# Attention on one Trainium2 core: the values of an odd step issued in front of the pair sums of the next even step

## The chip, the cores and the metric

The program runs on one core of a Trainium2 chip. The metric is the device time of one execution in microseconds (us); lower is better. Times of a run come from plain executions, and one further execution was taken by the hardware profiler. TensorE multiplies (PE in the rows, PEld for its weight loads), VectorE is DVE, ScalarE is ACT, GpSimd is POOL, SyncE (SP) issues most transfers.

## The reference, cut to what matters

Attention with rotary positions and a causal mask over x of (2, 2048, 1024), 32 heads of 32 on 8 key heads, then a layer norm, a block-wise feed-forward part, and a second layer norm, all float32:

```python
scores = jnp.einsum('bhqd,bhkd->bhqk', q, k) / math.sqrt(HEAD_DIM)
scores = jnp.where(causal[None, None, :, :], scores, jnp.float32(-1e+20))
attn = jax.nn.softmax(scores, axis=-1)
out = jnp.einsum('bhqk,bhkd->bhqd', attn, v)
```

The change touches only the order in which this part is issued.

## The kernel before

The program has stages one after the other: the projection of q, k and v (`project`), attention (`attend`), then the output projection, the norms and the feed-forward part. The change is in `attend`.

`attend` works through 16 groups p (2 batches x 8 key heads), each with the 4 query heads that share a key head. The 2048 queries are cut into 4 chunks c of 512 columns, and chunk c meets key tiles kt = 0 to 4c+3 of 128 rows. One (c, kt) is a step: 4 + 8 + 12 + 16 = 40 to a group, 640 in all, numbered x from 0 on through all groups. The last four steps of a chunk are diagonal: of their 512 query columns 512, 384, 256 and 128 count. Every chunk has an even number of steps, so its first step is even and its last is odd.

For step x the engines do this:

- TensorE, `scores(x, j)`: four matmuls, one a head, keys against queries into `ps_s`, three banks in turn. Each waits until the exponential three before it has read its bank (`exp_done`).
- ScalarE, `exps(x)`: four exponentials from `ps_s` to `probs`, a ring of five steps. They wait for the values of step x-5 (`pv_done`) and for the pair additions up to there (`added`).
- GpSimd, `mask(x)` on diagonal steps (zeroes in `probs`, signals `masked`), and in odd steps `add_pair(x)`: `probs` of steps x-1 and x added into `pairs`, two halves of two heads.
- TensorE, `values(x)`: four matmuls with 32 output columns each, side by side in the array, `probs` against `v_st`, summed over a chunk in `ps_o`. They wait for `exp_done`, on diagonal steps for `masked`, and at a chunk's start for `o_copied`.
- ScalarE, `copy_o`: when a chunk's values are complete, `ps_o` is copied out. In ScalarE's queue it stands behind the exponentials of the step two past the chunk's last (an odd step) and ahead of those of the next.
- TensorE, `pair_sums(x)` for odd x: four 32-column matmuls of `pairs` with ones into a bank of `ps_m`; VectorE's `sums_of` adds them to `l_sb`.

Beside that run the units: one unit is a matmul of 128 queries with up to 512 keys into `ps_m`, whose largest entry per query VectorE takes (L741, on the diagonal L737). They prepare the maxima 20 steps ahead (`LEAD`), so the last 20 steps have none. Units and pair sums share the four banks of `ps_m` (`MB`) in one common order of turns; each matmul waits until VectorE has read the bank four turns before (`m_used`). A table fixed ahead of the run (`FIRST`) deals four units to a step on average, more where TensorE has more columns to do.

Before the change TensorE issues in step x: each of the four scores with its share of units behind it, then the values of step x-2 (`LAG`), then, in even steps, the sums of the pair (x-4, x-3) (`SUM_LAG`). Each engine's program is written out in order; only semaphores join them. In the profile a value or sum matmul shows as two instructions, so a step's four are a group of x8 there, and x4 in the orders shown below.

Of the kernel before, what the change touches and what calls it, by code (L numbers as in the profile page):

```python
# [349 lines left out]
TOTAL = NQ * NSTEP  # L350
# [8 lines left out]
LAG = 2  # L359
# [82 lines left out]
def units_at(x):  # L442

    return range(FIRST[x], FIRST[x + 1]) if x < TOTAL else range(0)
# [25 lines left out]
def place(x):  # L470
    p, step = divmod(x, NSTEP)
    c, kt = STEPS[step]
    return p, c, kt, max(kt * P - c * CH, 0)


def ends_chunk(x):
    return 0 <= x < TOTAL and x % NSTEP + 1 in CHUNK_END
# [17 lines left out]
def attend(nc, qk_halves, v_keys, identity, w_o, perm, count, wo_hi, wo_lo, att_o, att_l, inv_parts, places):  # L495
    with ExitStack() as ctx:
# [62 lines left out]
        def diagonals_to(x):  # L559

            p, step = divmod(x, NSTEP)
            return p * NDIAG + sum(kt * P >= c * CH for c, kt in STEPS[:step + 1])

        @block.sync
        def _(sp):
# [20 lines left out]
            def store_o(x):  # L586
                p, c, _, _ = place(x)
                b, g = divmod(p, KV)
                n = p * CPB + c
                sp.wait_ge(o_copied, n + 1)  # L590
                sp.dma_start(att_o[b, g * GRP:(g + 1) * GRP, :, c * CH:(c + 1) * CH].rearrange("h d t -> (h d) t"),
                             o_sb[:, n % 2, :]).then_inc(o_stored[n % 2], DMA)

            def store_l(x):
                p, c, _, _ = place(x)
                b, g = divmod(p, KV)
                n = p * CPB + c
                sp.wait_ge(m_used, SUMS_TURN[x] + 1 + MB)
                sp.dma_start(att_l[b, g * GRP:(g + 1) * GRP, c * CH:(c + 1) * CH], l_sb[0:P:HD, n % 2, :]).then_inc(l_stored[n % 2], DMA)
# [82 lines left out]
        def _(pool):  # L682
# [17 lines left out]
            def add_pair(x):  # L700

                _, c, kt, off = place(x)
                first = place(x - 1)[3]
                pool.wait_ge(exp_done, GRP * (x + 1))
                if kt * P >= c * CH:
                    pool.wait_ge(masked, diagonals_to(x))
                if x >= 5:
                    pool.wait_ge(m_ready, SUMS_TURN[x - 4] + 1)
                if first < off:
                    pool.tensor_copy(pairs[:, x // 2 % 2, :, first:off], probs[:, (x - 1) % RING, :, first:off])  # L710
                for i in range(2):
                    heads = slice(2 * i, 2 * i + 2)
                    pool.tensor_tensor(pairs[:, x // 2 % 2, heads, off:CH], probs[:, (x - 1) % RING, heads, off:CH],  # L713
                                       probs[:, x % RING, heads, off:CH], ALU.add).then_inc(added, 1)
# [82 lines left out]
        @block.tensor  # L797
        def _(pe):
            def unit(n):
                p, one = UNITS[n]  # L800
                bank = UNIT_TURN[n] % MB
                pe.wait_ge(m_used, UNIT_TURN[n] + 1)
                if one[0] == "rows":
                    if n < EARLY:
                        pe.wait_ge(ident_in, DMA)
                    pe.wait_ge(max_found, p * CPB + one[1] + 1)
                    pe.transpose(ps_m[0:GRP * TPC, bank, 0:P], neg_max[:, :, :].rearrange("p j t -> p (j t)"),
                                 ident[:, :]).then_inc(m_ready, 1)
                else:
                    j, t, g = one  # L810
                    c = t // TPC
                    if (j, t % TPC, g) == (0, 0, 0):
                        pe.wait_ge(q_loaded[c], (p + 1) * Q_LOADS * DMA)
                        if c == 0:
                            pe.wait_ge(kv_loaded[p % 2], (p // 2 + 1) * KV_LOADS * DMA)
                    w = min(CH, (t + 1) * P - g * CH)
                    pe.matmul(ps_m[:, bank, 0:w], q_st[0:ROWS, c, j, t % TPC * P:(t % TPC + 1) * P],  # L817
                              k_st[0:ROWS, p % 2, g * CH:g * CH + w], start=True, stop=True).then_inc(m_ready, 1)

            def scores(x, j):  # L820
                p, c, kt, off = place(x)
                n = x * GRP + j
                if j == 0 and kt == 0:
                    pe.wait_ge(rows_loaded, (p * CPB + c + 1) * ROW_LOADS * DMA)
                if n >= SB:
                    pe.wait_ge(exp_done, n - SB + 1)
                pe.matmul(ps_s[:, n % SB, off:CH], k_st[0:ROWS + 2, p % 2, kt * P:(kt + 1) * P],  # L827
                          q_st[0:ROWS + 2, c, j, off:CH], start=True, stop=True).then_inc(s_ready, 1)

            def values(x):  # L830
                p, c, kt, off = place(x)
                if kt == 0 and x:
                    pe.wait_ge(o_copied, p * CPB + c)
                pe.wait_ge(exp_done, GRP * (x + 1))
                if kt * P >= c * CH:
                    pe.wait_ge(masked, diagonals_to(x))
                for j in range(GRP):
                    ins = pe.matmul(ps_o[j * HD:(j + 1) * HD, off:CH], v_st[:, p % 2, kt, :], probs[:, x % RING, j, off:CH],  # L838
                                    start=(kt == 0), stop=ends_chunk(x), skip_group_check=True)
                ins.then_inc(pv_done, 1)  # L840

            def pair_sums(x):
                off, turn = place(x - 1)[3], SUMS_TURN[x]
                pe.wait_ge(m_used, turn + 1)
                pe.wait_ge(added, 2 * (x // 2 + 1))
                for j in range(GRP):
                    ins = pe.matmul(ps_m[j * HD:(j + 1) * HD, turn % MB, off:CH], ones[:, :], pairs[:, x // 2 % 2, j, off:CH],  # L847
                                    start=True, stop=True, skip_group_check=True)
                ins.then_inc(m_ready, 1)

            pe.wait_ge(ones_ready, 1)
            pe.wait_ge(causal_ready, 3)
            for n in range(EARLY):
                unit(n)
            for x in range(TOTAL + SUM_LAG):
                ns = units_at(x)
                done = 0
                for j in range(GRP if x < TOTAL else 0):
                    scores(x, j)
                    upto = -(-len(ns) * (j + 1) // GRP)  # L860
                    for n in ns[done:upto]:
                        unit(n)
                    done = upto
                if 0 <= x - LAG < TOTAL:
                    values(x - LAG)
                if x - SUM_LAG + 1 in SUMS_TURN:
                    pair_sums(x - SUM_LAG + 1)

# [681 lines left out]
```

## Time and profile before

| | us |
|---|---|
| median of 3 runs | 3381.06 |
| lowest, highest | 3379.17, 3383.29 |
| the profiled execution, its own time | 3372.86 |
| its span, first to last instruction | 3371.1 |
| attention stage, first score to last value | 581 to 2620 |

Busy over the whole span: TensorE 96%, VectorE 69%, GpSimd 62%, ScalarE 48%. The time to predict is the median of plain runs, so a sum made from the profiled execution is carried over to it. In a timeline row the first number is the start, the second the length; a matmul's length includes its way through the array, so the starts of two neighbours, not their lengths, tell how fast the engine goes.

### The profile page before, as it was taken

How to read it: one execution, taken by the hardware profiler on the slowest of the kernel's cores; microseconds unless marked ns; L12 is line 12 of the kernel's file. 1: busy time of each engine (PE TensorE's matmuls, PEld its weight loads, DVE VectorE, ACT ScalarE, POOL GpSimd, SP SyncE). 2: the span in 40 equal slices, each digit the busy share in tenths (PEclk: the TensorE clock that was granted, in tenths of full speed). 3: DMA queues.
4: the chain of work that ended last, by engine and by line, in shares of the span. 5: the costliest groups of instructions: out<-in, count | busy, mean ns of one | idle time of the engine just before them, and what ended most of it. 6: DMA issues, size and time to landing. Idle time of an engine off the chain costs nothing. (4 is left out here: it accounts for less than half of the span.)

```text
span 3371.1 us, 51150 instructions
## 1 busy us (share of the span) xinstructions
PE 3226.2 (96%) x18554; PEld 1941.7 (58%) x18554; DVE 2319.1 (69%) x4766; ACT 1601.8 (48%) x3017; POOL 2085.2 (62%) x1455
## 2 busy tenths in 40 slices
PE   8999997999999999999999999999998899995996
PEld 7888885555555555555555555555553688862442
DVE  4323223988888888888888888888885466653885
ACT  3111110565566565566566566566566121214873
POOL 2444443577776776776776776776777255642775
PEclk9999997999999999999999999999999899997998
DMA  5443444010110110120110210210202433414231
GB/s 176 147 126 122 125 119 127 27 52 27 52 52 27 52 52 27 52 52 27 54 50 27 57 47 27 61 44 25 61 21 70 154 123 133 154 50 150 101 125 75
DMA packets 158635, 256.65 MB, mean 76 GB/s; under 512 B 46672, under 2 KB 55120, under 8 KB 156592
## 3 DMA queue, kind: packets, MB, share of 16 engines
q1 hardware_dynamic: 147888, 219.81, 21.2%
q0 software_dynamic: 10496, 33.57, 2.6%
q8 instruction: 149, 2.44, 0.3%
q14 instruction: 102, 0.84, 0.1%
HBM read 153.71 MB, written 98.57 MB: 75 GB/s over the span
## 5 line engine op out<-in xcount | busy, mean ns | idle before, releaser
L663 ACT ACTIVATE probs<-ps_s 128x512 f32<-128x512 f32 (+3 forms) x2560 | 1196.6, 542 | 841.6 <-PE ps_s L827 678.1
L713 POOL TENSOR_TENSOR pairs<-probs 128x1024 f32<-128x1024 f32 (+2 forms) x640 | 1231.6, 1945 | 436.2 <-ACT probs L663 388.1
L741 DVE TENSOR_REDUCE part_max<-ps_m 128x1 f32<-128x512 f32 x1536 | 1000.0, 684 | 81.8 <-PE ps_m L817 81.7
L827 PE MATMUL ps_s<-q_st,k_st 98*128 98x512 f32 (+3 forms) x2560 | 988.2, 399 | 10.7 <-ACT probs L663 6.8
L817 PE MATMUL ps_m<-k_st,q_st 96*128 96x512 f32 (+3 forms) x2560 | 905.7, 377 | 23.9 <-DMA q_st<-qk_halves 20.6
L827 PEld LDWEIGHTS ps_s<-q_st,k_st 98*128 98x128 f32 x2560 | 484.0, 190 | 559.2 <-ACT probs L663 258.4
L838 PE MATMUL ps_o<-probs,v_st 128*32 128x512 f32 (+3 forms) x5120 | 602.4, 542 | 1.9 <-POOL probs L697 1.9
L737 DVE CUSTOM_DVE_ANT_0 ps_m<-ps_m,causal 128x128 f32<-128x128 f32 (+3 forms) x1024 | 496.0, 498 | 126.2 <-PE ps_m L817 123.5
L817 PEld LDWEIGHTS ps_m<-k_st,q_st 96*128 96x128 f32 x2560 | 490.3, 193 | 111.9 <-issue 20.8
L847 PE MATMUL ps_m<-pairs,ones 128*32 128x512 f32 (+1 forms) x2560 | 306.5, 551 | 1.0 <-POOL pairs L713 1.0
L291 DVE SCALAR_TENSOR_TENSOR prod<-ps_qk,bqk,trig 128x512 f32<-128x512 f32 x160 | 109.0, 743 | 264.5 <-PE ps_qk L323 144.4
L323 PE MATMUL ps_qk<-x_hi,w_hi 128*128 128x512 f32 x640 | 250.4, 391 | 12.5 <-DVE x_lo L266 8.9
L774 DVE TENSOR_TENSOR l_sb<-ps_m,l_sb 128x512 f32<-128x512 f32 (+1 forms) x256 | 159.9, 625 | 142.8 <-PE ps_m L847 142.7
L235 ACT ACTIVATE halves<-prod 128x1024 fp32r<-128x1024 f32 x40 | 42.4, 1061 | 448.3 <-DMA qk_halves<-halves 297.2
L323 PE MATMUL ps_qk<-x_lo,w_hi 128*128 128x512 f32 x640 | 250.0, 391 | 0.0
L323 PE MATMUL ps_qk<-x_hi,w_lo 128*128 128x512 f32 x640 | 249.9, 390 | 0.0
L697 POOL TENSOR_SCALAR_AFFINE_SELECT probs<-probs 128x512 f32<-128x512 f32 x256 | 161.3, 641 | 128.9 <-ACT probs L663 128.8
L1235 PE MATMUL ps<-a_hi,wo_hi 128*128 128x512 f32 x512 | 206.2, 403 | 1.5 <-DVE a_lo L1183 1.5
L245 POOL TENSOR_TENSOR prod<-prod 128x512 f32<-128x512 f32 x40 | 76.2, 1905 | 205.2 <-DVE prod L291 205.2
L838 PEld LDWEIGHTS ps_o<-probs,v_st 128*32 128x32 f32 x5120 | 101.3, 108 | 173.5 <-ACT probs L663 128.6
L1235 PE MATMUL ps<-a_hi,wo_lo 128*128 128x512 f32 x512 | 200.8, 392 | 0.0
L1235 PE MATMUL ps<-a_lo,wo_hi 128*128 128x512 f32 x512 | 200.8, 392 | 0.0
(96 smaller groups left out, 3469.9 us busy)
## 6 DMA issues: line engine op xcount, KB each, us to landing
qk_halves<-halves SPq DMA_DIRECT2D x160, 256.0 KB
q_st<-qk_halves SPq DMA_DIRECT2D x64, 512.0 KB, 4.7
q_st<-qk_halves SPq DMA_DIRECT2D x64, 256.0 KB, 3.4
att_o<-o_sb SPq DMA_DIRECT2D x64, 256.0 KB, 2.4
z<-x_chunks SPq DMA_DIRECT2D x8, 2048.0 KB, 13.5
x<-x SPq DMA_DIRECT2D x32, 512.0 KB, 7.1
x_in<-x_chunks SPq DMA_DIRECT2D x7, 2048.0 KB, 11.8
att<-att_o SPq DMA_DIRECT2D x7, 2048.0 KB, 8.6
```

Source lines behind the costliest of these rows:

```text
L323: ins = pe.matmul(ps_qk[:, j % 2 if u == 0 else (j + QK_PAIRS) % 2, part, :], w[:, k, cols], x[:, u, k, :], start=(i == 0), stop=(i == len ...
L663: act.activation(probs[:, x % RING, j, off:CH], ps_s[:, n % SB, off:CH], ACT.Exp, scale=HD ** -0.5).then_inc(exp_done, 1)
L697: pool.affine_select(out=diagonal, in_=diagonal, compare_op=ALU.is_ge, fill=0.0, base=0, pattern=[[0, GRP], [1, P]], channel_multiplier=-1 ...
L713: pool.tensor_tensor(pairs[:, x // 2 % 2, heads, off:CH], probs[:, (x - 1) % RING, heads, off:CH], probs[:, x % RING, heads, off:CH], ALU. ...
L737: dve.tensor_tensor_reduce(ps_m[:, bank, 0:w], ps_m[:, bank, 0:w], causal[:, CH - w:CH], 1.0, LOWEST, ALU.add, ALU.max, part_max[:, j, t, ...
L741: dve.tensor_reduce(part_max[:, j, t, g:g + 1], ps_m[:, bank, 0:w], AX.X, ALU.max).then_inc(m_used, 1)
L774: dve.tensor_tensor(total, ps_m[:, turn % MB, off:CH], total, ALU.add).then_inc(m_used, 1)
L817: pe.matmul(ps_m[:, bank, 0:w], q_st[0:ROWS, c, j, t % TPC * P:(t % TPC + 1) * P], k_st[0:ROWS, p % 2, g * CH:g * CH + w], start=True, sto ...
L827: pe.matmul(ps_s[:, n % SB, off:CH], k_st[0:ROWS + 2, p % 2, kt * P:(kt + 1) * P], q_st[0:ROWS + 2, c, j, off:CH], start=True, stop=True). ...
L838: ins = pe.matmul(ps_o[j * HD:(j + 1) * HD, off:CH], v_st[:, p % 2, kt, :], probs[:, x % RING, j, off:CH], start=(kt == 0), stop=ends_chun ...
L847: ins = pe.matmul(ps_m[j * HD:(j + 1) * HD, turn % MB, off:CH], ones[:, :], pairs[:, x // 2 % 2, j, off:CH], start=True, stop=True, skip_g ...
L1235: ins = pe.matmul(ps[:, m % 4, :], w[:, k, m * P:(m + 1) * P], a[:, k, :], start=(k == 0 and i == 0), stop=(k == KT - 1 and i == 2))
```

## The change

TensorE no longer issues the values of step x-2 at the end of every step x. At the end of an odd step it issues none and goes from the last unit to the first score of the next step. At the end of an even step x it issues the values of x-2 and x-1, and then, as before, the sums of the pair (x-4, x-3). So the values of even steps stay where they were in relation to the scores, and those of odd steps come one step sooner. The programs of the other engines, the dealing of units, the buffers and banks are as before.

```diff
@@ -861,8 +861,10 @@
                     for n in ns[done:upto]:
                         unit(n)
                     done = upto
-                if 0 <= x - LAG < TOTAL:
-                    values(x - LAG)
+                if x % 2 == 0:
+                    for y in (x - 2, x - 1):
+                        if 0 <= y < TOTAL:
+                            values(y)
                 if x - SUM_LAG + 1 in SUMS_TURN:
                     pair_sums(x - SUM_LAG + 1)
```

TensorE, end of an odd step and the whole even step behind it, in a chunk's middle (scores `ps_s`, units `ps_m<-k_st,q_st`, values `ps_o`, sums `ps_m<-pairs`). Before:

```order
L817 MATMUL ps_m<-k_st,q_st 128x512
L838 MATMUL ps_o<-probs,v_st 32x512 x4
L827 MATMUL ps_s<-q_st,k_st 128x512
L817 MATMUL ps_m<-k_st,q_st 128x512 x2
L827 MATMUL ps_s<-q_st,k_st 128x512
L817 MATMUL ps_m<-k_st,q_st 128x256
L827 MATMUL ps_s<-q_st,k_st 128x512
L817 MATMUL ps_m<-k_st,q_st 128x512
L827 MATMUL ps_s<-q_st,k_st 128x512
L817 MATMUL ps_m<-k_st,q_st 128x512
L838 MATMUL ps_o<-probs,v_st 32x512 x4
L847 MATMUL ps_m<-pairs,ones 32x512 x4
```

And of the changed kernel, at the same place:

```order
L817 MATMUL ps_m<-k_st,q_st 128x512
L827 MATMUL ps_s<-q_st,k_st 128x512
L817 MATMUL ps_m<-k_st,q_st 128x512 x2
L827 MATMUL ps_s<-q_st,k_st 128x512
L817 MATMUL ps_m<-k_st,q_st 128x256
L827 MATMUL ps_s<-q_st,k_st 128x512
L817 MATMUL ps_m<-k_st,q_st 128x512
L827 MATMUL ps_s<-q_st,k_st 128x512
L817 MATMUL ps_m<-k_st,q_st 128x512
L838 MATMUL ps_o<-probs,v_st 32x512 x8
L847 MATMUL ps_m<-pairs,ones 32x512 x4
```

The group of values between the two steps is gone, and a second one stands behind that at the even step's end, ahead of the sums.

TensorE, from the end of the second step of a chunk (odd) to the end of the third, where ScalarE copies the previous chunk's `ps_o` in between. Before:

```order
L827 MATMUL ps_s<-q_st,k_st 128x512
L838 MATMUL ps_o<-probs,v_st 32x128 x4
L827 MATMUL ps_s<-q_st,k_st 128x512
L817 MATMUL ps_m<-k_st,q_st 128x512 x2
L827 MATMUL ps_s<-q_st,k_st 128x512
L817 MATMUL ps_m<-k_st,q_st 128x512
L827 MATMUL ps_s<-q_st,k_st 128x512
L817 MATMUL ps_m<-k_st,q_st 128x128
L827 MATMUL ps_s<-q_st,k_st 128x512
L817 MATMUL ps_m<-k_st,q_st 128x512
L838 MATMUL ps_o<-probs,v_st 32x512 x4
L847 MATMUL ps_m<-pairs,ones 32x256 x4
```

And of the changed kernel:

```order
L827 MATMUL ps_s<-q_st,k_st 128x512 x2
L817 MATMUL ps_m<-k_st,q_st 128x512 x2
L827 MATMUL ps_s<-q_st,k_st 128x512
L817 MATMUL ps_m<-k_st,q_st 128x512
L827 MATMUL ps_s<-q_st,k_st 128x512
L817 MATMUL ps_m<-k_st,q_st 128x128
L827 MATMUL ps_s<-q_st,k_st 128x512
L817 MATMUL ps_m<-k_st,q_st 128x512
L838 MATMUL ps_o<-probs,v_st 32x512 x8
L847 MATMUL ps_m<-pairs,ones 32x256 x4
```

The 128-column values are the last ones of the previous chunk; they now stand at the end of the chunk's first step, and the two steps' scores follow each other directly.

## Rows read from the trace of the kernel before

**Rows 1.** Busy time by stretch: length, PE, PEld, DVE, ACT, POOL, clock, DMA.
```profile
690.00:1280.00 590.00, 589.30 (x3777) 308.25 (x3776) 486.44 (x1192) 356.79 (x771) 427.29 (x302) 1.00 0.16 45
2560.00:2600.00 40.00, 35.24 (x199) 12.74 (x195) 21.33 (x17) 27.87 (x54) 29.43 (x18) 0.91 0.20 64
```

**Rows 2.** Lines' own view: count, ns min/median/max, first and last start.
```profile
L827 PE MATMUL ps_s<-q_st,k_st x2560: 220/396/794, 581.4 to 2615.6; 98*128 98x512 f32 x139, 98*128 98x384 f32 x20, 98*128 98x128 f32 x19, 98*128 98x256 f32 x19
...
L671 ACT ACTIVATE o_sb<-ps_o x64: 597/632/633, 612.9 to 2620.4; 128x512 f32<-128x512 f32 x64
```

**Rows 3.** Timeline of TensorE, a pair of full steps: start, length, instruction, count.
```profile
1504.79 0.50 PE L827 MATMUL ps_s<-q_st,k_st 98*128 98x512 f32 x1
1505.13 0.40 PE L817 MATMUL ps_m<-k_st,q_st 96*128 96x512 f32 x1
1505.37 0.40 PE L827 MATMUL ps_s<-q_st,k_st 98*128 98x512 f32 x1
...
1506.42 0.40 PE L817 MATMUL ps_m<-k_st,q_st 96*128 96x512 f32 x1
1506.75 1.07 PE L838 MATMUL ps_o<-probs,v_st 128*32 128x512 f32 x8
1507.75 0.50 PE L827 MATMUL ps_s<-q_st,k_st 98*128 98x512 f32 x1
1508.09 0.63 PE L817 MATMUL ps_m<-k_st,q_st 96*128 96x512 f32 x2
...
1509.61 0.39 PE L817 MATMUL ps_m<-k_st,q_st 96*128 96x512 f32 x1
1509.93 1.06 PE L838 MATMUL ps_o<-probs,v_st 128*32 128x512 f32 x8
1510.81 1.04 PE L847 MATMUL ps_m<-pairs,ones 128*32 128x512 f32 x8
```

**Rows 4.** Timeline of ScalarE, the same pair, exponentials of the odd step.
```profile
1505.41 2.06 ACT L663 ACTIVATE probs<-ps_s 128x512 f32<-128x512 f32 x4 [1.29 <-PE ps_s L827]
```

**Rows 5.** Timeline of TensorE, at two chunk borders of the same group.
```profile
1609.57 0.33 PE L827 MATMUL ps_s<-q_st,k_st 98*128 98x128 f32 x1
...
1610.63 0.85 PE L838 MATMUL ps_o<-probs,v_st 128*32 128x384 f32 x8
...
1623.61 0.64 PE L838 MATMUL ps_o<-probs,v_st 128*32 128x256 f32 x8
...
1626.76 0.43 PE L838 MATMUL ps_o<-probs,v_st 128*32 128x128 f32 x8
...
1628.76 0.50 PE L827 MATMUL ps_s<-q_st,k_st 98*128 98x512 f32 x1
```

**Rows 6.** Timeline of ScalarE, at the copy of `ps_o`.
```profile
1625.66 2.06 ACT L663 ACTIVATE probs<-ps_s 128x512 f32<-128x512 f32 x4 [1.32 <-PE ps_s L827]
1627.59 0.63 ACT L671 ACTIVATE o_sb<-ps_o 128x512 f32<-128x512 f32 x1
1628.06 2.12 ACT L663 ACTIVATE probs<-ps_s 128x512 f32<-128x512 f32 x4
```

**Rows 7.** Timeline of VectorE, start of the pair of rows 3.
```profile
1504.93 0.42 DVE L774 TENSOR_TENSOR l_sb<-ps_m,l_sb 128x256 f32<-128x256 f32 x1 [0.40 <-PE ps_m L847]
1505.57 1.29 DVE L741 TENSOR_REDUCE part_max<-ps_m 128x1 f32<-128x512 f32 x2 [0.21 <-PE ps_m L817]
```

**Rows 8.** Groups by shape: busy us, mean ns of one, idle before.
```profile
L663 ACT ACTIVATE probs<-ps_s 128x512 f32<-128x512 f32 x1792 | 943.4, 607 | 552.0 <-PE ps_s L827 446.2 <-POOL pairs L713 102.3
```

**Rows 9.** Timeline of TensorE in the last 20 steps; in brackets idle time and releaser.
```profile
2555.45 0.50 PE L827 MATMUL ps_s<-q_st,k_st 98*128 98x512 f32 x1 [0.30 <-ACT probs L663]
2555.87 1.07 PE L838 MATMUL ps_o<-probs,v_st 128*32 128x512 f32 x8
```

**Rows 10.** Timeline of ScalarE, the same step.
```profile
2554.80 2.06 ACT L663 ACTIVATE probs<-ps_s 128x512 f32<-128x512 f32 x4 [2.72 <-PE ps_s L827]
```

**Rows 11.** Timeline of GpSimd, masks of two steps of chunk 0.
```profile
1622.09 1.23 POOL L697 TENSOR_SCALAR_AFFINE_SELECT probs<-probs 128x512 f32<-128x512 f32 x2
```

## The prediction

> **What bounds the kernel now.** The window table comes first [rows 1]: in the attention stage TensorE is busy 589.3 of 590 us at full clock, VectorE 486 (82%), GpSimd 427 (72%), ScalarE 357 (60%). A busy matmul is no proof that TensorE streams at its peak, since one takes 0.40 us and the next starts 0.23 us later, so TensorE's timeline is read next, by starts. The stage runs from 581 to 2621 us, and 2560 scores at four to a step make 640 steps, of 3.19 us, 6.4 to a pair (odd step, then even step) [rows 2].
>
> In an undisturbed pair [rows 3] the starts follow a fixed pitch: score to maximum unit 0.23 or 0.24 us, unit to score the same (512 columns). Three intervals are longer, all at the borders between full-width matmuls (k_st, q_st) and the 32-column ones (values, sums):
> - going in: from the last full matmul to the values 0.33 and 0.32 (1506.42 to 1506.75, 1509.61 to 1509.93), against 0.235: 0.09;
> - going out: values of 512 columns followed by scores take 1.00 (1506.75 to 1507.75), and followed by sums 0.88 (1509.93 to 1510.81), though the weights change there as well: 0.11 to 0.12;
> - after going out: the first score to its follower 0.34 (1507.75 to 1508.09, 1504.79 to 1505.13), against 0.235: 0.10.
>
> A visit to the 32-column matmuls so costs 0.30 us beyond its columns. There are two visits in a pair before. Read over the whole stage, the three intervals hardly vary: 178 values-to-score intervals of 512 columns lie between 0.99 and 1.00, 238 values-to-sums between 0.88 and 0.89, 291 unit-to-values have a median of 0.32 (the pairs shown stand for them).
>
> **The change part by part.** Nothing is added or taken away: the same 5120 value matmuls and 2560 sum matmuls. The values of odd steps move forward, from the end of the next odd step to the end of the even step before it, behind those of their even neighbour and before the sums. So the visit at the end of each odd step goes: 320 visits x 0.30 = 96 us if TensorE sets the pace everywhere. What takes from this:
>
> (a) *The last 20 steps.* From 2551 on there are no units beside the scores, and a step's last score waits for ScalarE (idle 0.30 at 2555.45 [rows 9]). A gap of TensorE is no loss there. Ten pairs: 3 us not gained. The longer gap (two values and the sums, 2.8 us) outlasts the three full score banks (1.5 us of exponentials), but ScalarE then comes to a stretch that it limits anyway: before, a step's score part is 0.62 + 0.74 + 0.33 = 1.69 (first exponential, the score that it frees, the way to the values; the terms are those of (c)) and a pair takes 2 x 1.69 + 1.00 + 1.86 = 6.2; after, the eighth score comes at 0.62 + 4 x 0.49 + 0.74 = 3.3, the end of the stretch at 3.6, and with 2 x 0.88 + 0.98 that is 6.4. Up to 0.2 x 10 = 2 us lost; between +5 and -3 us if the clock is granted otherwise (it is 0.91 there [rows 1]). I take 2.
>
> (b) *Pairs with a copy.* ScalarE copies ps_o once a chunk, 64 times, after the exponentials of the odd step two past the chunk's end [rows 2, 6]. Before: exponentials 1625.66 to 1627.72, copy at 1627.59, the next exponentials at 1628.06; the fourth score of the even step, whose bank the first of these frees, starts at 1628.76, 0.70 behind [rows 5]. ScalarE's times here don't hang on the values (they start at 1626.76 and end at 1627.19, before the copy). After the change TensorE arrives 0.5 earlier (0.35 for values of 128 columns with the way out, and 0.1 on either side), and still waits for the exponential that starts at 1628.06: the fourth score, and with it the values, come when they came before. Gain nought in 63 pairs (one copy is in the tail): 19 us not gained. The 15 of them ahead of chunk 0 have narrow scores and the same order on ScalarE. Bounds: 0 to 0.15 a pair, the latter if that last score comes 0.1 earlier and the unit behind it overlaps; I take 0.
>
> That leaves 320 - 10 - 63 = 247 pairs x 0.30 = 74 us.
>
> (c) *Score banks in the other pairs.* Two steps of scores now follow each other with no values between, over three banks. ScalarE's four exponentials of 512 take 2.06 together, one alone 0.607 [rows 8], so one starts every 0.49 [rows 4]; the first starts 0.62 after the stretch begins (1504.79, 1505.41); a score can start about 0.74 after the start of the exponential that frees its bank (tail: exponential 2554.80, score effective 2555.54, that is 0.33 ahead of the values at 2555.87 [rows 9, 10]). So score 5 of the stretch (first of the even step) can start at 0.62 + 0.49 + 0.74 = 1.85, score 8 at 0.62 + 4 x 0.49 + 0.74 = 3.32. Natural times in the pair of [rows 3]: 1506.75 - 0.09 - 1504.79 = 1.87, and, since score 8 stands 0.23 ahead of the unit at 1509.61, 1509.38 - 1504.79 - 1.00 - 0.09 - 0.10 = 3.40. Both pass, by 0.02 and 0.08. Where the odd step has three units of 512 and not four, it is 0.1 late, in some 15 of these pairs. In pairs that begin with 128-column scores (1609.57 to 1610.63 [rows 5]) the fifth is free of its own work at 0.97, and its bank at 0.70 + 0.28 + 0.15 = 1.13: 0.15 x 60 = 9 us. In all 11; between 0 and 0.15 x 247 = 37.
>
> (d) *Maxima banks.* VectorE reads four banks in turn, units and sums. In the pair of [rows 3] it starts the sums 0.14 after the stretch begins, then a 512-wide unit every 0.60 (two take 1.29, one 0.69) [rows 7], and narrower ones in 0.2 to 0.5. With nine units: first unit done at 1.38, fifth at 3.39, ninth at 5.5. The ninth matmul needs the fifth read (3.39) and naturally comes at 3.6, and the sums need the sixth (3.99) and come 1.9 later. It passes. VectorE's share rises from 82 to 86%. Some pairs have an unlucky mix: I charge 3 us; between 0 and 0.1 x 247 = 25.
>
> (e) *Masks.* The values of odd diagonal steps are needed a step sooner. Worst is chunk 0: GpSimd's masks of steps 2 and 3 run from 1622.09 to 1623.32 [rows 11], and step 2's values started at 1623.61 [rows 5]. After the change this start comes 0.15 sooner against GpSimd (the pair before has a copy and keeps its length, 0.1 goes on either side of the removed visit, and a late bank gives 0.05 back), 1623.46, and step 3's values 0.46 behind it, 1623.92: 0.6 in hand. Nothing charged; 0 to 16 x 0.5 = 8 us as bound. The ring of five probs and the pairs' buffers are released no later than before.
>
> Sum: 96 - 3 - 19 - 2 - 11 - 3 = 58, say 58 us. The profiled execution (3372.9 with its span of 3371.1) would go to 3315; the median of the runs lies 8.2 above it, so 3381 - 58 = **3323 us**.
>
> The Trainium skill, page TensorEngine Tiling (Array Packing), section Key Properties, says that changing the tiling mode, not just the tile, drains TensorE; page TensorE: Matmul & The Clock Gate, section What happens when you issue a matmul, puts a drain at 128 cycles. By those figures a visit costs an estimated 2 x 53 ns = 0.11 us, and (b)'s 247 pairs would give 26 us instead of 74. The rows show 0.30, and the measurement decides for the sum.
>
> **The rivals.**
> 1. *Only part of the visit goes.* The 0.10 after going out may belong to something that comes back (a weight load that the border of the two steps exposes). Then 0.20 x 247 = 49, less 19 of the other terms (2 + 11 + 3 and 3 for more 128-column borders): about 30 us, 3351. Against it: it stands behind both kinds of visit and nowhere inside a stretch. The page's rule on drains is this rival at its extreme (an estimate, by itself).
> 2. *The copies cost nothing.* If the copy moves ahead of the exponentials that hold TensorE up, 310 x 0.30 - 16 = 77: 3304. Against: ScalarE's order is unchanged, and it copies after the odd step's exponentials.
> 3. *ScalarE takes over: slower.* A score waits for the exponential three before it. If in the unbroken stretch exponentials start every 0.61 (what one takes alone, 607 ns [rows 8]) and not every 0.49, score 8 comes at 0.62 + 4 x 0.61 + 0.74 = 3.80 against 3.40: 0.40 lost for 0.30 gained, +0.10 x 247 = 25, with the other terms +30: 3411. It decides from a pitch of 0.59. Against: four in a row take 2.06, seen in every full step.
> 4. *A wash.* VectorE idle in the long gap, then late: if the sums come first and the ninth unit waits 0.25 to 0.3 in most pairs, the gain is eaten: 3378. Against: (d); VectorE holds up to three banks of work at the gap's start.
>
> **How the numbers follow.** Forecast 0.72 (3323, by itself 3303 to 3345), part of the visit 0.12, copies free 0.06, ScalarE slower 0.05, wash 0.05. The range takes the forecast, rival 1 and rival 2: the low end 3300, the high end 3357. A measurement of this kernel tells about 0.2% (7 us) from no change. Faster 0.90, same 0.04, slower 0.06.
>
> **What would show it.** In the profile after: unit-to-score pitch 0.23 across the border of odd and even step; 16 value matmuls in one group, 1.77 long, then the sums; the total of intervals longer than columns once a pair; pairs of full steps 6.7 where they took 7.0; pairs with a copy as long as before; VectorE at 85 to 86% and ScalarE at 62% of the stage; the stage 58 us shorter and all else as it was. It is wrong if TensorE shows new waits for probs L663 in the fifth to eighth score of a stretch beyond 0.1 us, or for part_max L741; if the values wait for the masks of L697; or if values behind values take more than 0.88.

## The result, and the profile after

The changed kernel takes 3394.2 us (median of 7 runs), the kernel before 3380.5 on the same chip: ratio 1.0038, 95% interval 1.0026 to 1.0049. It is slower by 14 us, where 58 less were forecast. The profiled execution spans 3391.6 us against 3371.1; some 5 us of that lie ahead of the attention stage, in a part that the change leaves alone (first score at 586.6 us against 581.4).

The forecast saving is there to see. The timeline of TensorE in the changed kernel, a pair of full steps without a copy (start, length, instruction):

```profile
1517.59 0.50 PE L827 MATMUL ps_s<-q_st,k_st 98*128 98x512 f32 x1
1517.93 0.40 PE L817 MATMUL ps_m<-k_st,q_st 96*128 96x512 f32 x1
...
1519.21 0.40 PE L817 MATMUL ps_m<-k_st,q_st 96*128 96x512 f32 x1
1519.45 0.40 PE L827 MATMUL ps_s<-q_st,k_st 98*128 98x512 f32 x1
1519.69 0.63 PE L817 MATMUL ps_m<-k_st,q_st 96*128 96x512 f32 x2
...
1521.21 0.39 PE L817 MATMUL ps_m<-k_st,q_st 96*128 96x512 f32 x1
1521.53 1.93 PE L838 MATMUL ps_o<-probs,v_st 128*32 128x512 f32 x16
1523.28 1.04 PE L847 MATMUL ps_m<-pairs,ones 128*32 128x512 f32 x8
```

At the border of the two steps the unit goes to the score in 0.24 us (1519.21 to 1519.45) and the score on in 0.24, where [rows 3] had 0.33 + 1.00 + 0.34. Two steps' values are one group of 1.75. The pair ends 0.97 behind its last row, 6.7 us after its start; it was 7.0.

So something else ate more than was saved. The page of the changed kernel, its groups (busy, mean ns of one, idle before, releaser), says who waits now:

```profile
L741 DVE TENSOR_REDUCE part_max<-ps_m 128x1 f32<-128x512 f32 x1536 | 995.3, 684 | 11.6 <-PE ps_m L817 9.4
...
L817 PEld LDWEIGHTS ps_m<-k_st,q_st 96*128 96x128 f32 x2560 | 490.7, 193 | 174.7 <-DVE part_max L741 67.6
...
L774 DVE TENSOR_TENSOR l_sb<-ps_m,l_sb 128x512 f32<-128x512 f32 (+1 forms) x256 | 160.0, 625 | 315.6 <-PE ps_m L847 315.5
```

and its list of waits between 800 and 2400 us (waiter, waited for, total us, times, longest):

```profile
DVE l_sb L774 <- PE ps_m L847: 230.1, 203, 3.1
PEld ps_s L827 <- ACT probs L663: 74.0, 267, 0.7
PEld ps_m L817 <- DVE part_max L741: 45.1, 142, 0.5
...
PEld ps_m L817 <- DVE part_max L737: 19.3, 76, 0.5
...
DVE part_max L741 <- PE ps_m L817: 7.9, 38, 0.2
```

The same entries of the kernel before, same stretch of time:

```profile
PEld ps_s L827 <- ACT probs L663: 193.2, 305, 0.8
...
DVE l_sb L774 <- PE ps_m L847: 88.8, 204, 0.8
DVE part_max L741 <- PE ps_m L817: 69.5, 129, 0.9
...
PEld ps_m L817 <- DVE part_max L741: 12.0, 53, 0.4
PEld ps_m L817 <- DVE part_max L737: 8.1, 36, 0.5
```

VectorE idles in the long gap, waiting for the sums (89 us have become 230), and hardly ever waits for a unit any more (70 to 8): through the unbroken stretch it is behind, and TensorE's units wait for it (20 to 64).

Such a list counts how long the path of the weight loads (PEld) stood idle, which is not always time that TensorE lost. Its entry of scores waiting for ScalarE was larger before the change (193) than after it (74). But 174 of the 193 us stand before the first score behind a group of values, whose weight load is held back while the values still stream, as here in the kernel before; the score comes at its usual 1.00 behind the values all the same:

```profile
1507.75 0.19 PEld L827 LDWEIGHTS ps_s<-q_st,k_st 98*128 98x128 f32 x1 [0.84 <-ACT probs L663]
```

Inside the stretches this entry grew, from 19 to 74. What was lost is read further down, from the starts of the matmuls.

A window of the stage shows TensorE no longer busy throughout (583 of 590; [rows 1] had 589.3) and VectorE at 479, less than its 486 before and far from the 86% foretold:

```profile
690.00:1280.00 590.00, 583.20 (x3757) 315.41 (x3754) 479.33 (x1199) 349.78 (x768) 424.67 (x299) 1.00 0.15 43
```

The distance of each matmul's start from the one before it, less its columns' time and less what a visit costs, is TensorE's wait there. Summed over the 20 pairs of a group and averaged over the 14 groups that are neither first nor last, from all matmul starts of the two traces (us a group; score banks are those that ScalarE frees, maxima banks those that VectorE frees):

| pairs, by their odd step | score banks: before, after | maxima banks: before, after |
|---|---|---|
| with a copy: 1, 5, 13, 25 | 0.37, 2.03 | 0.28, 0.88 |
| many units in the even step: 19, 31 | 0.40, 0.57 | 0.68, 2.16 |
| odd step of 128 columns: 3, 11, 23, 39 | 0.05, 0.78 | 0.21, 0.68 |
| 384, then 256 columns: 9, 21, 37 | 0.05, 0.30 | -0.07, 0.59 |
| full steps: 7, 15, 17, 27, 29, 33, 35 | 0.00, 0.18 | -0.02, 0.31 |
| a group | 0.9, 3.9 | 1.1, 4.6 |

The split between the columns is rough, by some 0.1 us for each wait, because a matmul behind one that waited comes about 0.10 late as well and is counted in its own column: the unit behind the late score at 1514.63 (shown below) starts 0.34 after it, and not 0.235.

The removed visits save 20 x 0.30 = 6.0 us a group; new waits are 3.0 and 3.5. By the pairs' starts these groups took 125.79 us each before and 126.28 after, 0.5 more. Over the whole stage of the profiled executions, from the first score to the last value, the change cost 13.7 us (2038.7 and 2052.4): 7.3 from step 41 to step 619, of which some 1.5 belong to one short fall of the granted clock (0.57 from 1560 to 1564 us), 4.5 in the first 41 steps, and 1.9 in the last 20, where the clock was granted at 0.87 from 2560 to 2600 us (0.91 in [rows 1]).

### The profile page after: what moved, and what is told of

Same layout as the page of the kernel before. It is cut to its first block and busy times, and to the rows that moved or that the text cites. A ratio compares the mean times of both kernels' runs of the same rounds, so it can differ in the third digit from the quotient of the medians.

```text
span 3391.6 us, 51150 instructions
## 1 busy us (share of the span) xinstructions
PE 3228.8 (95%) x18554; PEld 1972.3 (58%) x18554; DVE 2299.9 (68%) x4766; ACT 1583.9 (47%) x3017; POOL 2080.3 (61%) x1455
## 5 line engine op out<-in xcount | busy, mean ns | idle before, releaser
L663 ACT ACTIVATE probs<-ps_s 128x512 f32<-128x512 f32 (+3 forms) x2560 | 1178.8, 551 | 875.9 <-PE ps_s L827 826.2
L741 DVE TENSOR_REDUCE part_max<-ps_m 128x1 f32<-128x512 f32 x1536 | 995.3, 684 | 11.6 <-PE ps_m L817 9.4
L827 PE MATMUL ps_s<-q_st,k_st 98*128 98x512 f32 (+3 forms) x2560 | 971.7, 395 | 21.2 <-ACT probs L663 15.2
L817 PE MATMUL ps_m<-k_st,q_st 96*128 96x512 f32 (+3 forms) x2560 | 938.1, 385 | 33.0 <-DMA q_st<-qk_halves 21.6
L838 PE MATMUL ps_o<-probs,v_st 128*32 128x512 f32 (+3 forms) x5120 | 541.5, 541 | 1.1 <-POOL probs L697 1.1
L838 PEld LDWEIGHTS ps_o<-probs,v_st 128*32 128x32 f32 x5120 | 134.9, 110 | 245.8 <-issue 117.9
L697 POOL TENSOR_SCALAR_AFFINE_SELECT probs<-probs 128x512 f32<-128x512 f32 x256 | 160.8, 639 | 126.6 <-ACT probs L663 125.4
```

The costliest lines, as they stand in the source:

```text
L663: act.activation(probs[:, x % RING, j, off:CH], ps_s[:, n % SB, off:CH], ACT.Exp, scale=HD ** -0.5).then_inc(exp_done, 1)
L697: pool.affine_select(out=diagonal, in_=diagonal, compare_op=ALU.is_ge, fill=0.0, base=0, pattern=[[0, GRP], [1, P]], channel_multiplier=-1 ...
L741: dve.tensor_reduce(part_max[:, j, t, g:g + 1], ps_m[:, bank, 0:w], AX.X, ALU.max).then_inc(m_used, 1)
```

## The experiments

The theory after the result: TensorE's long gap and long stretch cost waits of two kinds, each as large as half the saving. Rivals: one engine alone; or a loss spread evenly that hangs on neither.

**ScalarE's copy ahead of the exponentials** (changed kernel with this edit):

```diff
+                if ends_chunk(x - LAG):
+                    copy_o(x - LAG)
                 if x < TOTAL:
                     exps(x)
-                if ends_chunk(x - LAG):
-                    copy_o(x - LAG)
```

> The changed kernel with one edit: ScalarE copies ps_o ahead of the exponentials of the step two past a chunk's end, not behind them. Theory, two waits: in the changed kernel TensorE waits both for score banks (ScalarE) and for maxima banks (VectorE). The copy is in the middle of the unbroken stretch; the fourth score of the even step waits 0.31, 0.38, 0.41 and 0.41 us in the four pairs of a group that hold one (steps 1, 5, 13, 25). Copied early, in the long gap, these 1.5 us x 16 groups = 24 us go: 3394 - 24 = 3370, against before 0.997. Rival, VectorE alone: the copy's waits are covered by VectorE being late in the same steps, and the time stays at 3394 (1.004).

Measured: 3370.2 us, 0.9964 of before (0.9951 to 0.9976). From 1.0038 that is 25 us less, as the theory had it, and this version beats the kernel before. The four pairs shrink by 0.42, 0.45, 0.49 and 0.49 us (step 5: 6.67 to 6.22), the others stay within 0.06 (medians of the groups). Its list of waits, same stretch of time:

```profile
PEld ps_s L827 <- ACT probs L663: 48.5, 237, 0.3
PEld ps_m L817 <- DVE part_max L741: 44.9, 142, 0.5
```

Waits for ScalarE fell by a third and the longest from 0.7 to 0.3; those for VectorE stand. How the copy got in the way, in the changed kernel, ScalarE and then TensorE:

```profile
1511.53 2.06 ACT L663 ACTIVATE probs<-ps_s 128x512 f32<-128x512 f32 x4 [1.64 <-PE ps_s L827]
1513.45 0.63 ACT L671 ACTIVATE o_sb<-ps_o 128x512 f32<-128x512 f32 x1
1513.93 2.11 ACT L663 ACTIVATE probs<-ps_s 128x512 f32<-128x512 f32 x4
```

```profile
1514.18 0.22 PE L817 MATMUL ps_m<-k_st,q_st 96*128 96x128 f32 x1
1514.63 0.51 PE L827 MATMUL ps_s<-q_st,k_st 98*128 98x512 f32 x1 [0.22 <-ACT probs L663]
...
1515.30 1.93 PE L838 MATMUL ps_o<-probs,v_st 128*32 128x512 f32 x16
```

The last score starts at 1514.63, 0.70 behind the exponential at 1513.93, as in [rows 5, 6]; a 128-column unit ahead of it takes 0.06, so 0.39 of that is waiting.

**VectorE's load halved** (in the changed kernel, and as a control in the kernel before):

```diff
-dve.tensor_reduce(part_max[:, j, t, g:g + 1], ps_m[:, bank, 0:w], AX.X, ALU.max)
+dve.tensor_reduce(part_max[:, j, t, g:g + 1], ps_m[:, bank, 0:w // 2], AX.X, ALU.max)
```

and the same for the diagonal form.

> The changed kernel, but VectorE takes each unit's maximum over half its columns only (the other half is left out; TensorE's work is unchanged). Theory, two waits: the waits of units for their banks go, 4.6 us a group, 74 us in all, and those for score banks stay: 3320, 0.982 of before. Rival, ScalarE alone: the time stays within 10 us of 3394.

> The kernel before with the same halving, the control of the run before. Both theories: TensorE waits little for VectorE there (1.1 us a group above what a visit costs), so 18 us go: 3363, 0.995. If it gained as much as the changed kernel, the waits would be no effect of the change.

Measured: 3322.5 us, 0.9824 (0.9804 to 0.9844), and for the control 3360.2, 0.9940 (0.9918 to 0.9961). The changed kernel gains 72 us, the one before 20: VectorE's pace costs it 52 us more after the change, give or take 11 by the three intervals. In the profiled executions some 40 of them lie between steps 41 and 619 and 9 in the first 41 steps. ScalarE alone is refuted as cause, and by the first experiment VectorE alone is too. The changed kernel with the halving:

```profile
DVE l_sb L774 <- PE ps_m L847: 389.9, 209, 2.3
...
PEld ps_s L827 <- ACT probs L663: 81.7, 276, 0.8
...
PEld ps_m L817 <- DVE part_max L737: 7.6, 27, 0.5
```

In the list, units' waits for VectorE are nearly gone (64 to 10), those for ScalarE are as before the edit (82, 74). By the starts the waits before units still sum to 1.9 us a group more than in the control, a third of it behind the late scores of the pairs with a copy.

**The old order in two pairs of twenty** (changed kernel with this edit):

```diff
-                if x % 2 == 0:
-                    for y in (x - 2, x - 1):
-                        if 0 <= y < TOTAL:
-                            values(y)
+                if x % 2 == 0 and 0 <= x - 2 < TOTAL:
+                    values(x - 2)
+                if x % 2 == 0 and 0 <= x - 1 < TOTAL and joined(x + 1):
+                    values(x - 1)
+                if x % 2 == 1 and 0 <= x - 2 < TOTAL and not joined(x):
+                    values(x - 2)
```

with `joined(x)` true unless x % 40 is 19 or 31.

> The changed kernel with the old order in two of a group's twenty pairs, those whose odd step is 19 or 31 of the 40: there four wide units are followed by nine or seven narrow ones in the even step. Theory, two waits: these pairs are 0.79 and 0.44 us longer after the change than before, 1.23 x 16 = 20 us: 3374, 0.998 of before. Rival, the loss is spread evenly over all pairs (0.04 us each): undoing two of twenty gives 1 us, or loses the 0.6 x 16 = 10 us that their removed visits saved.

Measured: 3378.4 us, 0.9992 (0.9982 to 1.0002), 16 us below the changed kernel. The loss is not spread evenly; in the 14 groups pairs 17 and 19 together took 14.55 before, 15.01 after and 14.34 here (17 and 19 as one, since values move between them). What happens in pair 19, TensorE and VectorE of the changed kernel:

```profile
800.12 0.39 PE L817 MATMUL ps_m<-k_st,q_st 96*128 96x512 f32 x1
800.35 0.40 PE L827 MATMUL ps_s<-q_st,k_st 98*128 98x512 f32 x1
800.58 0.34 PE L817 MATMUL ps_m<-k_st,q_st 96*128 96x128 f32 x2
801.08 0.33 PE L817 MATMUL ps_m<-k_st,q_st 96*128 96x128 f32 x1 [0.16 <-DVE part_max L741]
801.25 0.45 PE L827 MATMUL ps_s<-q_st,k_st 98*128 98x512 f32 x1
801.74 0.33 PE L817 MATMUL ps_m<-k_st,q_st 96*128 96x128 f32 x1
802.30 0.39 PE L817 MATMUL ps_m<-k_st,q_st 96*128 96x256 f32 x1 [0.23 <-DVE part_max L737]
```

```profile
799.14 1.89 DVE L741 TENSOR_REDUCE part_max<-ps_m 128x1 f32<-128x512 f32 x3
800.94 0.69 DVE L737 CUSTOM_DVE_ANT_0 ps_m<-ps_m,causal 128x512 f32<-128x512 f32 x1
...
801.72 0.22 DVE L748 TENSOR_REDUCE neg_max<-part_max 128x16 f32<-128x64 f32 x1
```

Four wide units keep VectorE until 801.6. The narrow units of the even step would take TensorE 0.06 each, but each needs the bank of the unit four turns before it, and those are the wide ones. In the kernel before, the values stood between the two steps (790.18 to 791.18 there) and VectorE caught up under them:

```profile
790.18 1.07 PE L838 MATMUL ps_o<-probs,v_st 128*32 128x512 f32 x8
791.18 0.50 PE L827 MATMUL ps_s<-q_st,k_st 98*128 98x512 f32 x1
791.52 0.45 PE L817 MATMUL ps_m<-k_st,q_st 96*128 96x128 f32 x3
```

Pair 31 is of another kind than the expectation says. By the fixed table its even step has seven turns of `ps_m`, four of them 512 wide, and the whole pair has seven such units. VectorE is short of time there by its load: by the starts the last wide unit waits 0.37 us before the change as well as after it, and with VectorE's load halved the pair falls from 8.07 to 6.86 us (in the control from 7.62 to 7.13).

**Both helpers halved**, to see the visit's price by itself:

```diff
-act.activation(probs[:, x % RING, j, off:CH], ps_s[:, n % SB, off:CH], ACT.Exp,
+act.activation(probs[:, x % RING, j, off:(off + CH) // 2], ps_s[:, n % SB, off:(off + CH) // 2], ACT.Exp,
```

This goes together with VectorE's halving above, once in the changed kernel and once in the kernel before. `probs` is filled with ones at the start, and values and sums still read all its columns.

> The changed kernel with VectorE's maxima over half their columns and ScalarE's exponentials over half of theirs (the rest of probs keeps the ones it was filled with at the start; values and sums still read all columns). TensorE's work is unchanged and now sets the pace in every pair. Theory: against the next run, the same with the order of before, 320 visits at 0.30 us are saved, 96 us. Rival, only a part of a visit's cost goes with it (0.20 us): 64 us. Rival, nothing goes: 0.

> The kernel before with the same two halvings, the control of the run before. TensorE waited little there: 18 us for VectorE, some 11 for ScalarE, and about 10 in the last 20 steps: 3381 - 40 = 3340, 0.988.

Measured: 3267.7 us, 0.9666 (0.9651 to 0.9682), against 3339.2, 0.9878 (0.9862 to 0.9894). The joined order now wins by 71.5 us: sign and mechanism as the theory had them, the size lies between it (96) and its rival (64), nearer to the rival. The pairs' lengths tell which: those of full steps lose 0.33, 0.33, 0.33, 0.33 and 0.31 us each (17, 27, 29, 33, 35), the whole price of a visit, so nothing of it comes back. The rest is that TensorE still doesn't set the pace everywhere. By the method of the table above, pair 19 still waits 0.56 for maxima banks (0.17 in the control, the visit's 0.10 taken off), and the fifth score of pairs 11, 23, 39 and 3 waits 0.21, 0.10, 0.10 and 0.10, though there an exponential reads 64 columns. The halving hardly shortens this wait: in pair 11 the fifth score starts 0.37 us after the exponential that frees its bank, where it was 0.42 with 128 columns, and that exponential starts 0.26 after its own score. So it is mostly the way from a score to its exponential and back, not ScalarE's load. All waits before scores and units together are 1.9 us a group larger than in the control, 31 us in 16 groups, about what is missing.

**Joined where it pays**, copy early: the edits of the first and third experiment, with `joined(x)` true where x % 40 is one of 1, 5, 7, 11, 13, 15, 17, 25, 27, 29, 33, 35, 39.

> Values joined only in 13 of a group's 20 pairs (odd steps 1, 5, 7, 11, 13, 15, 17, 25, 27, 29, 33, 35, 39), the old order in the others, and ScalarE's copy early as in the first run. Theory, two waits: nine pairs that gained by the trace, 1.75 us together, and four with a copy, 0.13 each once the copy is early: 2.25 x 16 = 36 us below before: 3345, 0.989. Rival: waits are only handed on to the next pair, and it is within 7 us of before.

Measured: 3345.5 us, 0.9898 (0.9885 to 0.9912), 34 us below before, 36 expected. That the two agree so closely is in part luck: in the profiled executions steps 41 to 619 gained 41 us, and the first 41 and the last 20 steps lost 7. The waits are not handed on to the next pairs: by the method of the table, those before scores and those before units are each 0.9 us a group more than before the change, where the changed kernel had 3.0 and 3.5. In its list of waits (the program's lines stand four lower here) the units' entries are 33 us, between the 20 of before and the 64 of the changed kernel:

```profile
PEld ps_m L821 <- DVE part_max L745: 21.5, 81, 0.4
...
PEld ps_m L821 <- DVE part_max L741: 11.8, 52, 0.5
```

A window of the stage has TensorE at 589.1 of 590 and VectorE at 493, 84%:

```profile
690.00:1280.00 590.00, 589.11 (x3856) 318.11 (x3856) 493.30 (x1217) 361.80 (x786) 437.45 (x306) 1.00 0.16 45
```

## Why the prediction was wrong, step by step

- **The price of a visit** (0.30 us, 96 us in all): right, if anything a little low. Full pairs that wait little are 0.21 to 0.34 us shorter (7, 17, 27, 29, 35); with both helpers halved, 0.31 to 0.33. Rival 1, a part coming back, is out, and with it the estimate of 0.11 us from the figures of the Trainium skill, page TensorE: Matmul & The Clock Gate, section What happens when you issue a matmul.
- **(d) Maxima banks: the main failure.** Charged 3 us, bounded at 25, measured 52 (72 less 20). The prediction's own sign of being wrong, new waits for `part_max` L741, is there. The step worked through one pair, found it passing, and let it stand for all. Counts of units by step (nine in step 20, seven in step 32) could be read from the table that deals them out. What the average over pairs hides is how many wide units stand in one stretch (seven of 512 columns in pair 31) and their order (pair 19): a narrow unit costs TensorE 0.06 and needs a bank that a wide one of 0.60 holds. The claim "VectorE's share rises to 86%" is the same mistake from the other side; it took for granted that VectorE would find work in the long gap, and four banks hold too little of it. Rival 4, the wash, named this mechanism and was given 0.05; but the wait it expected in most pairs came mainly in some (two of twenty have 1.5 of the 3.5 us), and it took a second cause, ScalarE, to go beyond a wash.
- **(b) Pairs with a copy.** The chain on ScalarE was read rightly: the last score starts 0.70 behind the exponential that frees its bank, before and after. The conclusion, that nought is gained and nought lost, was wrong; it is the second step that failed. The values that left the odd step (128 columns, 0.24 us of work) are issued in the gap before, so a pair whose values start as late as ever has lost 0.24. Charged 19 us for unrealised gain; the copies alone cost 25 (first experiment), and each of these pairs keeps some 0.1 us of other waits.
- **(c) Score banks elsewhere.** Charged 11 us. Left after the early copy: by the method of the table 1.4 us a group more than before, 23 us. The 0.15 for pairs with 128-column scores came out at 0.15 to 0.27, but the pairs of 384 and 256 columns (0.05 a group before, 0.30 after) were not worked out. Rival 3's reason did not come: four exponentials still take 2.06 in a row, not four times 0.61.
- **(a) The last 20 steps**: charged 3 + 2. From step 619 to the stage's end the profiled executions took 70.8 us before and 72.7 after, which fits the 2; but over the nine kernels profiled here this stretch took 70 to 78 us, at mean granted clocks of 0.86 to 0.95 (0.95 before, 0.88 after), so no run settles this term.
- **(e) Masks**: right, no wait of any weight for L697 (1.1 us in all).

In sum 96 saved, less 52 (VectorE), 25 (copies), 23 (score banks) and 5 (the last 20 steps, as charged): 9 us slower, where 14 were measured. The sum is no closer than some 10 us: the 52 alone is known to 11 and holds 9 us of the stage's first steps, and with 0.32 us a visit the saving would be 102. So the sign follows from (d) and (b), while the last few us stay open. The range failed on its upper side because (d) and (b) were each bounded from a single pair, and the bounds were not added.

## What to carry to other kernels

Joining two short phases of the busiest engine saves what it costs to enter and leave them, and takes away the pause in which its helpers caught up. Before doing it, count for every stretch, not for the average one, how much work each helper still has when the pause used to begin, and how many buffers stand between; busy shares of 82% and 60% said nothing of it. A small job of a helper (here a copy of 0.6 us) belongs into the new pause, and where a stretch is too dense the old order can stay: chosen pair by pair and with the copy early, this change is worth 1.0%, made everywhere it costs 0.4%. The early copy in the old order was not run; its last scores waited 0.3 us a group there by the starts, so it could give some 5 us of those 34, an estimate.

## What the hardware showed that was not expected

A visit of TensorE to 32-column matmuls costs 0.30 us beyond its columns by the rows, 0.31 to 0.33 by the pairs from which one was taken away, and nearly the same in all widths seen. A third of it falls outside the visit itself (0.10 on the first score behind it), and the same 0.10 stands behind a score that had to wait (1514.63 to 1514.97 above), where no visit is. The Trainium skill, page TensorEngine Tiling (Array Packing), section Key Properties, says that a change of tiling mode drains TensorE. The traces agree that it costs, and show about three times the prediction's estimate of 0.11 us; no run here tells a drain from the rest of the price.

How soon a score follows the exponential that frees its bank hangs on the exponential's width. It starts 0.70 us after the start of one of 512 columns (before and after the change), 0.42 after one of 128 and 0.37 after one of 64 (fifth score of pair 11, changed kernel and both halved). So three banks bind a stretch of short scores even where the exponential reads only 64 columns.
